# Prologue of a fused LoRA and fake-quantisation kernel: transposing DMAs in place of TensorE turns, and low halves on GpSimd

## The chip, the cores and the metric

One core of one Trainium2 chip runs the kernel. The metric is device microseconds (us) from the first to the last instruction of one launch, as the median of three runs.

## What is computed

The input `x` has 64 requests, 32 heads (or time steps) and 512 channels. Four stages follow one another, each a conditional layer plus a feed-forward layer:

```python
# stage 0: long convolution along the 512 channels, one kernel per head, mask, layer norm,
# int8 fake-quantised linear layer (w1), GELU, int8 fake-quantised linear layer (w3), residual
K = 2 * einsum('hn,hnl->hl', Ct, exp(P)).real
y = causal_conv(x, K) + x * D;  y = y * (arange(512) < length)
v = gelu(fake_quant(layernorm(y)) @ fake_quant(w1).T + b1)
x1 = x + fake_quant(v) @ fake_quant(w3).T + b3
# stage 1: base layer + top-2 of 8 LoRA experts, then a bit-plane weight W2 (8 positive, 8 negative masks)
x2 = x1 + lora_moe(x1) @ W2.T
# stage 2: each request's own LoRA adapter (32 slots), then a layer with 8 attention-weighted experts
c = x2 @ Wc.T + b + own_adapter(x2);  x3 = x2 + expert_layer(c)
# stage 3: per-request 32x32 map over the heads, then a linear layer with merged LoRA weights
out = per_request_map(x3) @ W3.T + bias
```

`fake_quant` divides by the row's largest magnitude over 127, rounds, clips to [-127, 127] and multiplies back.

## The kernel before

The 2048 rows of 512 are worked in four chunks (`NCH`) of 8 heads, 512 rows each; a chunk is four row tiles `j` of 128 rows. Wide matmuls are done in fp16 with every value split into a high and a low half (three passes of the PE), so each weight that is loaded is split once: ScalarE writes the high half (`split_hi`), VectorE the low half (`w_lo`). The int8 layers use integers in bf16, which are exact.

Every engine has its instructions in an order written out by hand, and semaphores join them. After the **prologue** come `pair(0, 1, opening=True)`, then `pair(1, 2)` and `pair(2, 3)` in a loop, then `pair(3, None)` and the last projection. A `pair(c, cn)` does stages 1 and 2 of chunk `c` and stage 0 of chunk `cn` side by side. The prologue builds what is needed first, and does stage 0 of chunk 0:

- the convolution kernels of heads 0 to 7: `factors(0)` on VectorE, `kernels(0)` on the PE, a write to memory (`write_kernels`, L301), and a read back as sliding windows (`load_toeplitz`, L274) into the tile `toeplitz`, two tiles deep;
- `w2`: the bit-plane weight, from 4 MB of masks; `m1(k, m)`: its product with the stage 1 base weight, four banks `k` of four steps; `bw`; `adapters(n)`: the adapters' gathered A matrices;
- the int8 weights w1 and w3: `weight_scale(i)` (L783), `rounded_weight(i)` on ScalarE (L442), `clipped_weight(i)` (L791), then `turned_weight(i)` on the PE (L1183) and `integer_weight(i)` from PSUM on ScalarE (L449);
- for the four row tiles of chunk 0: `conv` (PE, L1276), `masked` (VectorE, L811 to L815), the reciprocal deviation on GpSimd (`norms_of`, L364, L366), `norm` and the scale (VectorE, L825, L826, L818 to L820), rounding (`t1`, ScalarE, L496), clipping to bf16 (`first_clip1`, L832), `turn1` (four PE matmuls with an identity) and `dq1` (ScalarE, PSUM to `qT`, L534), `g1` (the first int8 layer), `scaled` (L857), the bias on GpSimd (`bias_of`, L372), GELU, `gelu_max` (L818), `t2`, `first_clip2`, `turn2`, `dq2`, and when all four are there `g2` (the second int8 layer), `x1_sum` (L867, L868) and `x1_low` (L887). The pair's first matmul needs `x1_low` of the first quarter.

In the loop the rows of later chunks are already turned by transposing DMAs (`turn_rows`, L280), not by the PE. In the opening pair VectorE also makes the eight low halves of the own-adapter B rows, 128x512 each (`adapter_rows_lo`, L1077): three before `gates`, two behind it, three behind `x2`. ScalarE makes their high halves (`adapter_rows_hi`, L487). The rows were gathered from memory by GpSimd behind its biases (L386). `own_adapter` and `own_adapter_low` (L946) follow on VectorE, and the PE waits for the latter.

The SP queue issues, in this order: parameters and `x`; w1; the four mask loads; three rows broadcast to 128 partitions (gamma, beta, bias); the kernels' write, `toeplitz` 0 and 1; the stage 1 base weight `wcn`; w3; `toeplitz` 2 and 3 (they wait for the convolutions that free the tile); small weights; `WqkT` and `WcT` once the w1 and w3 tiles are free; the write of the other heads' kernels; two more weights; then the loads of chunk 1.

## Time and profile before

| | us |
|---|---|
| median of three runs | 453.08 (452.77 to 455.25) |
| the profiled execution, its own time | 455.86 |
| its span, first to last instruction | 454.0 |
| PE busy (of the span) | 410.5 (90%) |
| VectorE busy | 337.3 (74%) |
| ScalarE busy | 181.0 (40%) |
| GpSimd busy | 84.8 (19%) |
| first matmul of the opening pair | 97.41 |

The span is 1.86 us shorter than the execution's own time, and that is 2.8 us above the median. A busy share is an average over the stages: the prologue up to 97.4 us, the opening pair up to 171, the loop up to 324.4 and the rest have different limits, so each must be read by itself. Idle time of an engine costs only where another engine, and in the end the last instruction, waits for it.

### The profile page before, as it was taken

The page shows a single profiled execution, that of the slowest core. Times are in us where ns is not written, and L with a number is a line of the kernel's source. Part 1 is how long each engine was busy: PE and PEld are TensorE (multiplying, and loading weights), DVE is VectorE, ACT ScalarE, POOL GpSimd, SP SyncE. Part 2 cuts the span into 40 slices and gives each one's busy share as a digit, 9 for nine tenths or more (in the row PEclk, how much of TensorE's full clock was granted, in tenths as well). Part 3 has the DMA queues.
Part 4 walks back from the last instruction along what each step waited for, and adds up shares of the span by engine and source line. Part 5 has one row for each costly group of instructions (what it writes and reads, how often), then busy time and mean ns, then how long its engine had stood idle before and what let it go on. Part 6 is the DMA issues. An engine that isn't in the chain of part 4 may idle for free.

```text
span 454.0 us, 7901 instructions
## 1 busy us (share of the span) xinstructions
PE 410.5 (90%) x3080; PEld 218.5 (48%) x3080; DVE 337.3 (74%) x761; ACT 181.0 (40%) x289; POOL 84.8 (19%) x92
## 2 busy tenths in 40 slices
PE   0469959789997999999999999999999999999995
PEld 0336523346455554545555454645544555344441
DVE  7895496787899967779885959987697944456564
ACT  3756525647226553121665312276231153221111
POOL 0000148100320310012040001125730000033433
PEclk9986976999998999999999999999999999999998
DMA  7966814281101114120012420111330000087762
GB/s 238 421 214 239 239 65 121 64 287 58 56 1 25 25 35 151 47 95 13 15 24 53 155 80 35 24 23 27 82 124 0 1 3 0 2 162 175 150 162 92
DMA packets 48813, 42.94 MB, mean 95 GB/s; under 512 B 32752, under 2 KB 34832, under 8 KB 48144
## 3 DMA queue, kind: packets, MB, share of 16 engines
q1 hardware_dynamic: 47632, 40.18, 30.1%
q0 software_dynamic: 1152, 2.36, 2.0%
q8 instruction: 19, 0.31, 0.3%
q14 instruction: 10, 0.08, 0.1%
HBM read 30.92 MB, written 4.28 MB: 78 GB/s over the span
## 4 chain that ended last, share of the span: by engine, by line
PE 67%; DVE 22%; ACT 5%; issue 4%; DMA 0%; POOLq 0%; POOL 0%; DVEq 0%
PE out L1168 34%; PE row L1168 8%; PE row L1276 7%; PE misc L1168 6%; PE row L1161 4%; PE out L1161 3%; DVE mid L867 2%; DVE mid L868 2%; DVE small L818 1%; ACT mid L515 1%; PE turned L1168 1%; DVE mid L978 1%; DVE row_tiles L826 1%; DVE row_tiles L825 1%; PE out L1183 1%
## 5 line engine op out<-in xcount | busy, mean ns | idle before, releaser
L1168 PE MATMUL out<-mid,M 128*128 128x512 f16 x192 | 44.3, 379 | 1.8 <-DVE mid L887 1.6
L1168 PE MATMUL row<-row_tiles,X 128*128 128x512 f16 x192 | 44.4, 379 | 1.1 <-DVE X L983 1.1
L496 ACT ACTIVATE row_tiles<-row_tiles,cst,small 128x512 f32<-128x512 f32 x32 | 25.9, 809 | 46.1 <-DVE small L820 45.7
L364 POOL TENSOR_TENSOR small<-small,cst 128x1 f32<-128x1 f32 x16 | 7.3, 454 | 193.1 <-DVE small L815 193.1
L1168 PE MATMUL out<-Wqk,mid 128*128 128x512 f16 x192 | 42.9, 379 | 0.4 <-DVE mid L951 0.2
L1168 PE MATMUL out<-mid,Wc 128*128 128x512 f16 x192 | 42.8, 379 | 0.0
L1168 PE MATMUL out<-mid,Wf 128*128 128x512 f16 x192 | 42.7, 379 | 0.0
L400 POOL TENSOR_TENSOR mid<-mid,gamma_row 128x512 f32<-128x512 f32 x16 | 20.3, 1270 | 95.7 <-DVE mid L1147 95.7
L1276 PE MATMUL row<-toeplitz,x_in_chunk 128*64 128x512 f32 (+3 forms) x256 | 37.3, 445 | 0.0
L372 POOL TENSOR_TENSOR row_tiles<-row_tiles,b_row 128x512 f32<-128x512 f32 x16 | 21.0, 1318 | 68.7 <-DVE row_tiles L857 68.6
L1168 PEld LDWEIGHTS row<-row_tiles,X 128*128 128x128 f16 x192 | 18.5, 98 | 24.7 <-DVE X L983 2.1
L1168 PEld LDWEIGHTS out<-mid,M 128*128 128x128 f16 x192 | 17.9, 98 | 25.4 <-DVE mid L887 3.4
L1168 PEld LDWEIGHTS out<-Wqk,mid 128*128 128x128 f16 x192 | 18.6, 98 | 23.4 <-DVE mid L951 1.5
L1168 PEld LDWEIGHTS out<-mid,Wc 128*128 128x128 f16 x192 | 18.3, 98 | 21.8 <-DVE mid L927 0.6
L1168 PEld LDWEIGHTS out<-mid,Wf 128*128 128x128 f16 x192 | 18.6, 98 | 20.8
L1276 PEld LDWEIGHTS row<-toeplitz,x_in_chunk 128*64 128x64 f32 x256 | 17.4, 139 | 21.0 <-issue 18.7
L1139 DVE SCALAR_TENSOR_TENSOR toeplitz<-row,toeplitz 128x512 f16<-128x512 f32 x16 | 11.0, 690 | 20.1 <-ACT toeplitz L649 20.1
L649 ACT ACTIVATE toeplitz<-row 128x512 f16<-128x512 f32 x16 | 9.6, 597 | 40.6 <-PE row L1168 40.6
L1201 PE MATMUL out<-small,M 32*128 32x64 f16 x128 | 7.5, 235 | 18.1 <-ACT M L424 15.4
L818 DVE TENSOR_REDUCE small<-row_tiles 128x1 f32<-128x512 f32 x32 | 21.8, 682 | 1.2 <-ACT row_tiles L500 0.7
L515 ACT ACTIVATE mid<-mid 128x512 f16<-128x512 f32 x16 | 10.1, 630 | 30.6 <-DVE mid L868 30.6
L1161 PE MATMUL row<-w1q,qT 128*128 128x512 bf16 x64 | 18.7, 428 | 2.1 <-ACT qT L534 2.1
(257 smaller groups left out, 771.3 us busy)
## 6 DMA issues: line engine op xcount, KB each, us to landing
toeplitz<-s_kernels SPq DMA_DIRECT2D x16, 512.0 KB, 4.0
x_in_chunk<-xT SPq DMA_DIRECT2D x16, 256.0 KB, 3.5
out<-mid SPq DMA_DIRECT2D x16, 256.0 KB, 2.6
X<-w SPq DMA_DIRECT2D x2, 1024.0 KB, 9.6
mid<-masks_p SPq DMA_DIRECT2D x2, 1024.0 KB, 13.1
mid<-masks_n SPq DMA_DIRECT2D x2, 1024.0 KB, 15.5
Wf<-AsN SPq DMA_DIRECT2D x1, 1024.0 KB, 7.7
X<-Wc SPq DMA_DIRECT2D x1, 1024.0 KB, 8.0
```

The source lines that it names most:

```text
L372: G.tensor_tensor(YM[:, j, :], YM[:, j, :], bb1[:, :], ALU.add).then_inc(sem["v_ready"], 1)
L400: G.tensor_tensor(osb[:, t % 4, :], osb[:, t % 4, :], bb3[:, :], ALU.add).then_inc(sem["rows_biased"], 1)
L496: A(YM[:, j, :], YM[:, j, :], Id, bias=magic, scale=scale[:, j:j + 1]).then_inc(done, 1)
L515: A(xhl[:, 0, o, :], x1T[:, o, :], Cp, scale=SX1).then_inc(sem["x1_hi"], 1)
L649: A(phl[:, t % 2, 0, :], YB[t % 2][:, :], Cp, scale=1.0 / SW).then_inc(sem["p_hi"], 1)
L818: link(V.tensor_reduce(am[:, j:j + 1], YM[:, j, :], AX.X, ALU.max, apply_absolute_value=True))
L867: link(STT(x1T[:, o, :], (YB[0], YB[1], U, TB)[o][:, :], wsc[:, 4 + o:5 + o], SB, Mu, Mu))
L868: STT(x1T[:, o, :], x1T[:, o, :], vec[:, V_B3 + o:V_B3 + o + 1], xTc[:, o, :], A, A).then_inc(sem["x1_ready"], 1)
L1139: STT(phl[:, t % 2, 1, :], YB[t % 2][:, :], 1.0 / SW, phl[:, t % 2, 0, :], Mu, Su).then_inc(sem["p_lo"], 1)
L1161: return P.matmul(o, lhsT, rhs, start=start, stop=stop)
L1168: last = P.matmul(o, lhsT(a), rhs(b), start=start and n == 0, stop=stop and n == NP)
L1276: last = P.matmul(YB[j % 2][64 * s:64 * s + 64, 0:D - 128 * k], xTc[:, k, n:n + B], toep[:, j % 2, s, 128 * k:D], start=k == 0, stop=k == ...
```

## The change

The prologue is ordered anew on every engine and in the SP queue.

- **Weights w1 and w3**: ScalarE writes the clipped integers as bf16 into a scratch tile (`wint`), and four transposing DMAs each bring them to `w1q` and `w3q`. The eight groups of PE turns and the copies from PSUM are gone.
- **First rows**: `first_clip1` and `first_clip2` now clip on both sides in fp32, ScalarE subtracts the rounding constant and writes bf16 (`i1`, `i2`), and `turn_rows(0, ...)` turns them by DMA, as in the loop. `turn1`, `turn2`, `dq1`, `dq2` are gone.
- **Toeplitz windows** of tiles 2 and 3 go to tiles that are still free (`qT`, `w3q`), so all four are issued in a row.
- **SP order**: masks before w1; the three broadcast rows behind the toeplitz loads; WcT, WqkT behind the last turn of rows.
- **Adapters, convolutions, `m1`, `g1`** are interleaved otherwise on the PE; `weight_scale(1)` comes after the third norm.
- **Own-adapter rows**: ScalarE scales the eight gathered rows in place ahead of the first `x1_hi` (`adapter_rows_scaled`), writes their high halves in the opening pair as before, and GpSimd subtracts the eight low halves. VectorE's `adapter_rows_lo` is gone.

```diff
+        first_toep = [toep[:, 0], toep[:, 1]] + [w[:, :, :].rearrange("p k n -> p (k n)").bitcast(fp32).rearrange(
+            "p (s n) -> p s n", s=2) for w in (qT, w3q)]
+        wint = [mid(4 * i, 4, bf16).rearrange("p (o n) -> p o n", o=KD) for i in range(2)]
...
             def load_toeplitz(c, pairs, first=False):
                 for j in pairs:
-                    if not first or j >= 2:
+                    if not first:
                         sp.wait_ge(sem["y_ready"], c * NJ + (j - 1))
                     src = bass.AP(ktoe.tensor, (c * HC + 2 * j) * KPAD, [[1, 128], [KPAD, 2], [1, D]])
-                    sp.dma_start(toep[:, j % 2, :, :], src).then_inc(sem["toep"][j % 2], 16)
-            def turn_rows(c, ready):
-                for j in range(NJ):
+                    if first:
+                        sp.dma_start(first_toep[j], src).then_inc(sem["toep" if j < 2 else "first_toep"][j % 2], 16)
+                    else:
+                        sp.dma_start(toep[:, j % 2, :, :], src).then_inc(sem["toep"][j % 2], 16)
+            def turn_rows(c, ready, tiles=range(NJ)):
+                for j in tiles:
                     sp.wait_ge(ready, c * NJ + (j + 1))
                     sp.dma_start_transpose(qT[:, :, 128 * j:128 * j + 128], YQ[:, j % 2, :]).then_inc(
                         sem["turned"][j % 2], 16)
...
-            sp.dma_start(w1n, w1.rearrange(kp, p=128)).then_inc(ld["w1"], 16)
             for i in range(2):
                 half = slice(16 * i, 16 * i + 16)
                 sp.dma_start(planes[:, 0, half], masks_p[:, half]).then_inc(sem["masks"][i], 16)
                 sp.dma_start(planes[:, 1, half], masks_n[:, half]).then_inc(sem["masks"][i], 16)
-            for i, dst in enumerate((gam, bet, bb1)):
-                sp.dma_start(dst[:, :], rows[i:i + 1, :].to_broadcast([128, D])).then_inc(ld["rows"], 16)
+            sp.dma_start(w1n, w1.rearrange(kp, p=128)).then_inc(ld["w1"], 16)
             def write_kernels(heads, n, done):
                 sp.wait_ge(sem["k_final"], n)
                 sp.dma_start(ktoe[heads, 0:D].rearrange("h (q r) -> q h r", r=RN), Ksb[:, heads]).then_inc(done, 16)
+            def turn_weight(i):
+                for o in range(KD):
+                    sp.wait_ge(sem["wq_int"], 4 * i + o + 1)
+                    sp.dma_start_transpose((w1q, w3q)[i][:, :, 128 * o:128 * o + 128], wint[i][:, o, :]
+                                           ).then_inc(sem["wq_turned"][i], 16)
             write_kernels(first, 1, sem["kd_written"])
             sp.wait_ge(sem["kd_written"], 32)
-            load_toeplitz(0, (0, 1), first=True)
+            load_toeplitz(0, range(NJ), first=True)
+            for i, dst in enumerate((gam, bet, bb1)):
+                sp.dma_start(dst[:, :], rows[i:i + 1, :].to_broadcast([128, D])).then_inc(ld["rows"], 16)
             sp.dma_start(wcn, Wc1.rearrange(kp, p=128)).then_inc(ld["wcn"], 16)
             sp.dma_start(w3n, w3.rearrange(kp, p=128)).then_inc(ld["w3"], 16)
-            load_toeplitz(0, (2, 3), first=True)
+            turn_weight(0)
             sp.dma_start(bl1, Bl1.rearrange(kp, p=128)).then_inc(ld["bl1"], 16)
-            sp.dma_start(a1s, A1T.rearrange(kp, p=128)).then_inc(ld["a1"], 16)
-            sp.dma_start(Wrf[:, :, :], WrT.rearrange(kp, p=128)).then_inc(ld["wr"], 16)
-            sp.dma_start(a2s, A2T.rearrange(kp, p=128)).then_inc(ld["a2"], 16)
-            sp.wait_ge(sem["wq_tr"], KD)
+            sp.dma_start(a1s, A1T.rearrange(kp, p=128)).then_inc(ld["small"], 16)
+            sp.dma_start(Wrf[:, :, :], WrT.rearrange(kp, p=128)).then_inc(ld["small"], 16)
+            sp.dma_start(a2s, A2T.rearrange(kp, p=128)).then_inc(ld["small"], 16)
+            turn_rows(0, sem["clip1"])
+            turn_rows(0, sem["clip2"], (0, 1))
+            turn_weight(1)
+            turn_rows(0, sem["clip2"], (2, 3))
+            sp.dma_start(stage[1], WcT.rearrange(kp, p=128)).then_inc(ld["wc"], 16)
             sp.dma_start(stage[0], WqkT.rearrange(kp, p=128)).then_inc(ld["wqk"], 16)
-            sp.wait_ge(sem["wq_tr"], 2 * KD)
-            sp.dma_start(stage[1], WcT.rearrange(kp, p=128)).then_inc(ld["wc"], 16)
             write_kernels(rest, 2, sem["k_rest_written"])
             sp.wait_ge(sem["m1_ps"], KD)
...
-            pl.wait_ge(sem["idx_ready"], 2)
+            pl.wait_ge(sem["idx_ready"], 1)
             pl.wait_ge(sem["w2_ps"], KD)
             for j in range(NJ):
                 bias_of(0, j)
                 for g in (2 * j, 2 * j + 1):
                     pl.indirect_dma_start(bgs[:, g], None, Bs, bass.IndirectOffsetOnAxis(ap=bidx[:, g:g + 1], axis=0)
                                           ).then_inc(sem["bg_gathered"], 16)
+            for g in range(HC):
+                pl.wait_ge(sem["bg_scaled_hi"], HC + g + 1)
+                G.tensor_tensor(BG[:, 1, g, :], bgs[:, g], BG[:, 0, g, :], ALU.subtract).then_inc(sem["bg_lo"], 1)
...
-            def integer_weight(i):
-                for o in range(KD):
-                    act.wait_ge(sem["wq_tr"], 4 * i + o + 1)
-                    bank = TURNED[i][o]
-                    A((w1q, w3q)[i][:, :, 128 * o:128 * o + 128], bank[:, :].rearrange("p (k n) -> p k n", k=KD),
-                      Id, bias=nmagic).then_inc(sem["wq_drained"], 1)
+            def integer_weight(i, outs=range(KD)):
+                for o in outs:
+                    act.wait_ge(sem["wq_clipped"], 4 * i + o + 1)
+                    A(wint[i][:, o, :], (w1n, w3n)[i][:, o, :], Id, bias=nmagic).then_inc(sem["wq_int"], 1)
...
+            kernels(0)
+            act.wait_ge(sem["w2_bits"], 1)
+            w2_rows(0), w2_rows(1), w2_rows(2), w2_rows(3)
+            for n in range(8, 12):
+                adapters(n)
+            rounded_weight(0)
+            for n in range(12, 16):
                 adapters(n)
             integer_weight(0)
...
+            def adapter_rows_scaled():
+                act.wait_ge(sem["bg_gathered"], 16 * HC)
+                for g in range(HC):
+                    A(bgs[:, g], bgs[:, g], Cp, scale=SW).then_inc(sem["bg_scaled_hi"], 1)
             def adapter_rows_hi():
-                act.wait_ge(sem["bg_gathered"], 16 * HC)
                 act.wait_ge(sem["kd_written"], 32)
                 act.wait_ge(sem["k_rest_written"], 16)
+                act.wait_ge(sem["bg_scaled_hi"], HC)
                 for g in range(HC):
-                    A(BG[:, 0, g, :], bgs[:, g], Cp, scale=SW).then_inc(sem["bg_hi"], 1)
+                    A(BG[:, 0, g, :], bgs[:, g], Cp).then_inc(sem["bg_scaled_hi"], 1)
...
+            def integer_row(j, slot_free, clipped, done):
+                if slot_free:
+                    act.wait_ge(sem["turned"][j % 2], slot_free)
+                act.wait_ge(clipped, j + 1)
+                A(YQ[:, j % 2, :], YM[:, j, :], Id, bias=nmagic).then_inc(done, 1)
+            def i1(j):
+                integer_row(j, j >= 2 and turned_rows(0, 0, j - 2), sem["clipped1"], sem["clip1"])
+            def i2(j):
+                integer_row(j, turned_rows(0, 0, j + 2) if j < 2 else turned_rows(0, 1, j - 2), sem["clipped2"], sem["clip2"])
...
-            integer_weight(1)
+            t1(0, 0)
+            waves(1, rest)
+            i1(0)
+            act.wait_ge(sem["sw_ps"], 1)
+            A(sw1[:, :], U[:, :], Cp).then_inc(sem["sw_row"], 1)
+            t1(0, 1), i1(1)
             m1_hi(0)
-            t1(0, 0), t1(0, 1), dq1(0, 0)
-            t1(0, 2), dq1(0, 1)
+            t1(0, 2), i1(2)
             t1(0, 3)
-            dq1(0, 2), gelu(0, 0), dq1(0, 3), gelu(0, 1), t2(0, 0), gelu(0, 2), t2(0, 1)
+            rounded_weight(1)
+            i1(3)
             m1_hi(1)
-            dq2(0, 0), gelu(0, 3), dq2(0, 1), t2(0, 2)
+            gelu(0, 0), t2(0, 0), gelu(0, 1), i2(0), t2(0, 1)
+            integer_weight(1, (0, 1))
+            gelu(0, 2)
+            m1_hi(2)
+            i2(1)
+            integer_weight(1, (2, 3))
+            gelu(0, 3), t2(0, 2), i2(2)
+            t2(0, 3)
             act.wait_ge(sem["bw_ps"], 1)
             A(BW[:, 0, :], U[:, :], Cp, scale=SM1).then_inc(sem["bw_hi"], 1)
-            t2(0, 3)
-            m1_hi(2)
-            dq2(0, 2), kernels(1), dq2(0, 3), kernels(2)
+            i2(3)
             m1_hi(3)
+            kernels(1), kernels(2)
             split_hi(0), split_hi(1)
             row_scales(0)
+            adapter_rows_scaled()
...
+            def first_clip(j, ready, done):
+                v.wait_ge(ready, j + 1)
+                TS(YM[:, j, :], YM[:, j, :], MAGIC - QMAX, MAGIC + QMAX, ALU.max, ALU.min).then_inc(done, 1)
...
-                    w_lo(2), adapter_rows_lo(0, 3)
+                    w_lo(2)
                 if not with_next:
                     scaled_lora()
                 gates(c)
-                if opening:
-                    adapter_rows_lo(3, 5)
...
+            masked(0, 0), masked(0, 1)
             v.wait_ge(ld["rows"], 48)
+            norm(0, 0)
+            for i in range(KD):
+                step(TS(gx[:, i, :], ident, wsc[:, i:i + 1], None, Mu))
+            own()
+            V.memset(nothing, 0.0).then_inc(sem["sw_diag"], 1)
+            masked(0, 2), first_clip1(0), norm(0, 1), masked(0, 3), first_clip1(1), norm(0, 2)
+            weight_scale(1)
+            first_clip1(2), norm(0, 3)
+            m1_low(0)
+            scaled(0, 0), first_clip1(3), scaled(0, 1)
             clipped_weight(1)
+            factors(1, rest, T - HC)
+            gelu_max(0, 0), scaled(0, 2), gelu_max(0, 1), first_clip2(0), scaled(0, 3)
             m1_low(1)
+            first_clip2(1), gelu_max(0, 2)
+            first_clip2(2), gelu_max(0, 3)
+            m1_low(2)
+            first_clip2(3)
             v.wait_ge(sem["bw_hi"], 1)
             STT(BW[:, 1, :], U[:, :], SM1, BW[:, 0, :], Mu, Su).then_inc(sem["bw_lo"], 1)
+            m1_low(3)
             kernel_skip(1, rest)
+            w_lo(0), w_lo(1)
...
+            for n in range(8, 12):
+                adapters(n)
             pe.wait_ge(sem["k_copied"], 1)
+            conv(0, 0, True), conv(0, 1, True)
+            for n in range(12, 16):
+                adapters(n)
+            conv(0, 2, True), conv(0, 3, True)
             weight_scales()
+            m1(0, 0), m1(0, 1), m1(0, 2), m1(0, 3)
+            g1(0, 0, True)
+            m1(1, 0), m1(1, 1)
+            g1(0, 1, True)
+            m1(1, 2), m1(1, 3)
+            g1(0, 2, True)
+            m1(2, 0), m1(2, 1)
             g1(0, 3, True)
+            m1(2, 2), m1(2, 3), bw(0), bw(1), bw(2), bw(3), m1(3, 0), m1(3, 1), m1(3, 2), m1(3, 3)
+            kernels(1), kernels(2)
+            row_scales(0)
             pe.wait_ge(sem["sw_row"], 1)
             g2(0, 0, True), g2(0, 1)
```

## Rows read from the trace of the kernel before

**Rows 1.** Busy time by stage: us, then each engine's busy us, clock, DMA.
```profile
44.00:97.40 53.40, 42.85 (x224) 20.98 (x221) 38.68 (x83) 26.57 (x43) 18.93 (x20) 0.87 0.47 142
97.40:171.00 73.60, 70.64 (x583) 39.40 (x584) 64.11 (x145) 37.75 (x55) 11.05 (x12) 0.98 0.18 53
```
**Rows 2.** Timeline of the opening pair, 125 to 140.
```profile
125.57 1.89 DVE L1077 SCALAR_TENSOR_TENSOR BG<-mid,BG 128x512 f16<-128x512 f32 x3
...
139.08 1.11 PE L1168 MATMUL out<-mid,BG 128*128 128x64 f16 x32 [2.95 <-DVE mid L946]
```
**Rows 3.** The chain that ended last: start us, us, what.
```profile
66.30 0.61 ACT qT L534
...
82.49 1.68 DVE Wc L714
...
85.81 0.61 DVE small L818
```
**Rows 4.** Timeline of VectorE: start us, us, instruction.
```profile
40.77 2.29 DVE L783 TENSOR_REDUCE small<-X 128x4 f32<-128x2048 f32 x1 [5.42 <-DMA X<-w]
...
48.41 0.74 DVE L825 SCALAR_TENSOR_TENSOR row_tiles<-row_tiles,small,gamma_row 128x512 f32<-128x512 f32 x1
...
56.68 0.69 DVE L811 TENSOR_TENSOR row_tiles<-row,length_mask 128x512 f32<-128x512 f32 x1 [5.63 <-PE row L1276]
...
58.24 0.73 DVE L825 SCALAR_TENSOR_TENSOR row_tiles<-row_tiles,small,gamma_row 128x512 f32<-128x512 f32 x1
...
60.78 0.41 DVE L832 TENSOR_SCALAR row_integers<-row_tiles 128x512 bf16<-128x512 f32 x1
...
74.86 0.67 DVE L818 TENSOR_REDUCE small<-row_tiles 128x1 f32<-128x512 f32 x1
...
87.75 0.43 DVE L832 TENSOR_SCALAR row_integers<-row_tiles 128x512 bf16<-128x512 f32 x1
```
**Rows 5.** Page: DMA issues, count, KB each, median us from issue to landing.
```profile
X<-Wc SPq DMA_DIRECT2D x1, 1024.0 KB, 8.0
...
b_row<-rows SPq DMA_DIRECT2D x1, 256.0 KB, 18.2
...
s_kernels<-BG SPq DMA_DIRECT2D x1, 48.0 KB, 2.9
...
s_kernels<-BG SPq DMA_DIRECT2D x1, 16.0 KB, 6.4
```
**Rows 6.** Issues of the SP queue in order of time.
```profile
22.82 0.34 SPq L301 DMA_DIRECT2D s_kernels<-BG  x1
```
**Rows 7.** Busy time in two stretches; the last column is GB/s.
```profile
16.00:24.00 8.00, 5.64 (x95) 4.76 (x96) 6.97 (x27) 4.40 (x9) 0.00 (x0) 1.00 1.01 417
...
30.00:34.00 4.00, 2.71 (x43) 2.35 (x44) 3.93 (x7) 4.00 (x8) 0.00 (x0) 0.62 0.94 240
```
**Rows 8.** Groups by line from 44 to 97: busy us, mean ns, idle before.
```profile
L386 POOL DMA_INDIRECT mid<-Bs,small x8 | 8.1, 1012 | 1.9 <-issue 1.9
...
L372 POOL TENSOR_TENSOR row_tiles<-row_tiles,b_row 128x512 f32<-128x512 f32 x4 | 5.5, 1378 | 1.9 <-DVE row_tiles L857 1.9
...
L857 DVE SCALAR_TENSOR_TENSOR row_tiles<-row,small,sw_row 128x512 f32<-128x512 f32 x4 | 3.0, 749 | 4.0 <-PE row L1161 4.0
```
**Rows 9.** The transposing DMAs of the loop: issue ns, then us to landing.
```profile
L280 SPq DMA_TRANSPOSE qT<-row_integers x24: 1188/1190/1292, 137.1 to 323.4; - x24
...
DMA to landing us min/median/max: 2.4/2.5/3.2
```
**Rows 10.** Timeline of the PE: the first convolution of chunk 1.
```profile
108.75 4.53 PE L1276 MATMUL row<-toeplitz,x_in_chunk 128*64 128x512 f32 x32
```
**Rows 11.** Busy time in single us; the third number from the end is the clock.
```profile
31.00:32.00 1.00, 0.71 (x13) 0.68 (x14) 0.97 (x2) 1.00 (x3) 0.00 (x0) 0.50 1.03 240
...
140.00:141.00 1.00, 1.00 (x29) 1.00 (x26) 0.97 (x2) 0.97 (x2) 0.00 (x0) 0.61 0.36 77
```
**Rows 12.** Timeline, 66 to 68: VectorE beside a GpSimd bias.
```profile
66.95 1.63 DVE L826 SCALAR_TENSOR_TENSOR row_tiles<-row_tiles,small,beta_row 128x512 f32<-128x512 f32 x1
```

181 lines of the change are left out of this document (40 added, 141 removed).

## The prediction, made before the changed kernel was run

> **What bounds the kernel now.** I read the busy time by stage first. From 97.4 us on the PE is the bound: of the 73.6 us of the opening pair it idles 3.0, and 2.95 of these are one gap [rows 1, 2]. Before 97.4 nothing is full: between 44 and 97.4 the PE idles 10.6 us of 53.4, VectorE 14.7, and the clock averages 0.87 [rows 1]. So a prologue that is shorter by one us should end the kernel one us earlier, and later stages matter only at that one gap.
>
> The chain that ended last shows why the prologue is long [rows 3]: it hops through PE turns, ScalarE copies to `qT`, and the second kernel's `factors` on VectorE (82.49 to 85.81, 3.3 us), which stand in front of the last two `gelu_max`/clip steps. VectorE's own timeline gives marks to measure against [rows 4]: it scans w3 at 40.77, starts `norm(0, 0)` at 48.41, has to wait for `conv(0, 2)` until 56.68, starts `gelu_max(0, 0)` at 74.86 and the last clip at 87.75; the pair's first matmul comes at 97.41.
>
> **Part 1: the data come earlier.** The kernels' write was issued at 22.82 and landed 6.4 us later, at 29.2, and only then could the windows be loaded [rows 5, 6]; the other write, into an empty queue, took 2.9. It had the masks, w1 and 0.79 MB of broadcast rows ahead of it. The rows go behind: at 417 GB/s [rows 7] that is 1.9 us less, so the write has nearly an empty queue and lands at 22.8 + 3.2 = 26.0. The four window loads are 2.1 MB at the 240 GB/s of such loads [rows 7], 8.7 us, with 1.1 us to start: 35.8. The rows follow, 0.79 MB in 2 to 3 us: they land at 39.0. w1 behind the masks ends where the masks did, less the 1.9: 25. VectorE can then do `weight_scale(0)`, the 24 heads' angles, the clips and the two `masked` by 39, all ahead of the rows. GpSimd needs the rows too, since its first wait is for them, and its two small operations take 0.95. So `norm(0, 0)` starts at 40.0, 8.4 us earlier than at 48.41. This is the largest term.
>
> **Part 2: VectorE from `norm(0, 0)` to `gelu_max(0, 0)`.** Its new order contains four norms of 2.54 (58.24 to 60.78), two `masked` of 1.56 (56.68 to 58.24), the scan of w3 with its two small steps, 2.6 [rows 4], eight clips of 0.35 to 0.4 (3.0), two `scaled` of 0.7 [rows 8], one `m1_low` of 0.6, the diagonal, 1.0, and `factors`, 3.3 [rows 3]: 10.2 + 3.1 + 2.6 + 3.0 + 1.4 + 0.6 + 1.0 + 3.3 = 25.2, and 0.3 of waits, 25.5. Before, the same stretch took 74.86 - 48.41 = 26.4. It is 0.9 shorter although `factors` moved in, because the wait for `conv(0, 2)` is gone. `gelu_max(0, 0)` starts at 65.5. What could stall VectorE here is hidden: `conv(0, 2)` and `(0, 3)` have their own tiles and end near 41 and 44; the row turns go 1.19 us of issue and 2.5 to landing [rows 9] where the PE turned and ScalarE copied in 0.61 [rows 3], and `g1(0, 0)` runs at 49, `g1(0, 1)` at 53, while `scaled(0, 0)` is reached at 58.6. If that cover were gone, each us of a turn would cost one.
>
> **Part 3: to the last clip.** GpSimd now paces: a bias of 1.38 and two gathers of 1.25 with their issue [rows 8] make 3.9 per tile, from `scaled(0, 0)` at 58.6; the last bias ends at 71.7. ScalarE has four more instructions here, the integer copies of w3, and reaches `gelu(0, 3)` at 75.1. Then `gelu`, `t2(0, 2)`, clip, `gelu_max(0, 3)`, `t2(0, 3)`, clip: 0.6 + 0.7 + 0.4 + 1.0 + 0.9 + 0.5 = 4.1, the last clip at 79.2. That is 13.7 for what took 12.9: 0.8 lost.
>
> **Part 4: to the first matmul of the pair.** `i2(0, 3)` ends at 79.9. The SP queue is in order and has four turns of w3 (from 75.2) and the turn of row tile 2 in front, 5 x 1.19 [rows 9], so the last turn is issued at 81.1 and lands at 83.7. `g2(0, 0)` takes 0.9, two `x1_sum` and one `x1_low` are five VectorE passes of 0.7 to 0.75, 3.7: 88.3. It took 9.7 and now takes 9.1, 0.6 gained. ScalarE's eight new passes (`adapter_rows_scaled`, 0.54 each, 4.3) begin at 81.9 and end at 86.2, when `x1_sum(0, 0)` is just done; `x1_low(0, 0)` stands behind `x1_sum(0, 1)` on VectorE anyway, so they cost nothing; without the late turns they would cost up to 4.3. Behind the last turn SP brings 5.3 MB up to and with the windows and `x` of chunk 1, from 82.4 on: 95 at 417 GB/s, 104 at 240, 97 if only the windows are slow [rows 7]. `conv(1, 0)` needs them 11.3 us into the pair (108.75 less 97.41) [rows 10], at 101.7: hidden, by 5 us or so, and at the slow end 2 to 3 us would show.
>
> But the PE now has nothing but `row_scales` between 75.3 and 83.7. When the PE resumed at 31.3 after a pause its clock was at 0.50, and after the gap of 2.95 it fell in the us from 140 [rows 11], that is from 2.4 to 1.2 GHz. So I take most of the four `g2` at half rate: 3.8 us of work become about 5.9, and the pair is 2.1 later, at 90.4. Bounds: 0, if the clock holds, and 3.8, if all four are slow.
>
> Prologue: 8.4 + 0.9 - 0.8 + 0.6 - 2.1 = 7.0 us.
>
> **Part 5: the opening pair.** The PE's gap of 2.95 ends with `own_adapter_low`, and VectorE runs without a pause before it; three of the removed low halves, 1.89 less 0.09 of overlap, are in that run [rows 2]. So the gap shrinks by 1.8, to 1.15, and the fall of the clock behind it, part of four us at 1.2 GHz, worth 1.6 [rows 11], should go too: 3.4. The other five low halves lay beside PE work. GpSimd's eight subtractions are of the bias's size, 1.3 to 1.6 [rows 8], 10 to 13 us beginning 6.4 us into the pair; its next duty, the deviation of `masked(1, 0)`, comes behind `gated_low`, and `norm(1, 0)` wants it only after `x2` and two more `masked`. A half us is taken off for the shared work. 2.9 us.
>
> Sum: 7.0 + 2.9 = 9.9. The profiled execution took 455.86 (span 454.0 and 1.86 around it), the median 453.08; the same gain gives 446.0 and 443.2. I predict **443.2 us**.
>
> **Rivals.**
> *The clock holds* (0.10): the rows show falls behind two pauses, not that every pause brings one. Then 2.1 come back: 441.
> *GpSimd holds VectorE up* (0.13). Beside a bias one VectorE pass took 1.63 in place of 0.75 [rows 12]. If each of the eight subtractions costs 0.9 and they fall on `gates`, 7.2 less 0.9 of slack would be lost behind it; half of them probably meet waits, so 3: 446. The Trainium skill, GPSIMD Engine Reference, Specifications, states that GpSimd's SBUF interfaces are shared with VectorE and contend with its instructions of two SBUF inputs; by that rule `w_lo(2)` and `w_lo(3)` are held as well, and the trace's one long pass is of this kind.
> *The turns are slow beside bulk loads* (0.14); this is the one that ends slower. The 2.5 us were seen in a quiet queue; a load of 1 MB among others took 8.0 [rows 5, 9]. All eight row turns lie in the chain through the two-deep tile: at 5 us to landing the pair starts 2.4 later, at 8 us 7.7, at 10 us 13.7 later. From about 9 us the change loses: 453 and more. For it: w3 and small weights are in the queue with the first turns, gathers with the last. Against it: the last turns see no loads ahead. The Trainium skill, DMA: Bandwidth & Descriptors, Rules for kernel authors, says that all queues run on the same 16 engines and interleave; by that, turns would share the rate, not wait for whole loads.
> *The rows come late* (0.10). Everything in part 2 hangs on them. Issued last of a pile they took 18.2 us [rows 5]; at that they land at 46 and 7 us are lost, 450; at 49 nothing is left. Less lies ahead of them now.
>
> **Numbers.** The forecast has 0.53, with 439.5 to 447. To hold 8 in 10 the range reaches from 438 to 451, which takes in the clock, GpSimd, and turns up to 8 us. A difference under 0.5% (2.3 us) can't be told from none. Faster: 0.53 + 0.10 + 0.13 and 0.08 of the last two, 0.84; same 0.07; slower 0.09.
>
> **What would show it.** The write lands near 26 and `norm(0, 0)` starts near 40; `gelu_max(0, 0)` near 65.5; last clip near 79; first matmul of the pair near 90, with the clock at half from about 81; turns land in 2.5 to 3.2 us; the opening pair has a PE gap near 1 us and the stages after it last as before. Wrong, if rows land behind 42, if turns take over 5 us, or if `gates` stretches.

## The result: 0.9% faster, about a third of the forecast gain

The changed kernel took 449.84 us (median of 7 runs, 448.68 to 450.52) where the kernel before took 452.77 (7 runs beside them, 452.0 to 455.25). The ratio is 0.9913, 95% interval 0.9885 to 0.9941: 3.9 us by the ratio, 2.9 by the medians, where 9.9 were forecast. The direction and the range (438 to 451) held; the size did not. The kernel before has two kinds of executions: of the 61 that were timed beside the kernels of this document, 40 took 451.9 to 453.2 us and 21 took 454.9 to 455.9, none between, and the recorded one, 455.86, is of the longer kind.

What the profile after shows, against the marks of the forecast (us):

| Mark | Before | Forecast | After |
|---|---|---|---|
| Kernels' write landed, next issue on SP | 29.20 | 26.0 | 26.98 |
| `norm(0, 0)` | 48.41 | 40.0 | 38.87 |
| `gelu_max(0, 0)` | 74.86 | 65.5 | 65.68 |
| Last clip | 87.75 | 79.2 | 78.66 |
| Last turn landed, `g2(0, 0)` starts | 92.17 | 83.7 | 84.43 |
| First matmul of the opening pair | 97.41 | 90.4 | 90.39 |
| Length of the opening pair | 80.29 | 77.4 | 81.27 |

The length of the opening pair is from its first matmul to the first matmul of the next one, 97.41 to 177.70 before and 90.39 to 171.66 after. So the prologue ended where it was forecast, to a tenth of a us (on the way there, errors of about 1 us cancel), and what went wrong lies in the last line and in one thing that the table can't show.

The stages of [rows 1] in the changed kernel:

```profile
44.00:97.40 53.40, 37.65 (x161) 16.93 (x160) 42.74 (x78) 34.37 (x56) 17.58 (x17) 0.87 0.66 178
97.40:171.00 73.60, 70.19 (x583) 38.12 (x581) 61.51 (x137) 35.49 (x54) 21.08 (x20) 0.98 0.21 57
```

In the second stretch GpSimd (the fifth engine) is busy 21.08 us instead of 11.05, VectorE 61.51 instead of 64.11. VectorE's timeline in the changed kernel, the rows that answer to [rows 4]: `norm(0, 0)`, `gelu_max(0, 0)` and the last clip.

```profile
38.87 0.75 DVE L849 SCALAR_TENSOR_TENSOR row_tiles<-row_tiles,small,gamma_row 128x512 f32<-128x512 f32 x1
...
65.68 0.68 DVE L842 TENSOR_REDUCE small<-row_tiles 128x1 f32<-128x512 f32 x1
...
78.66 0.43 DVE L870 TENSOR_SCALAR row_tiles<-row_tiles 128x512 f32<-128x512 f32 x1 [0.29 <-ACT row_tiles L518]
```

The PE's timeline of the changed kernel around the pair's start. A number in brackets at a line's end is the PE's idle time before it:

```profile
90.39 7.93 PE L1189 MATMUL out<-mid,M 128*128 128x512 f16 x36
...
108.98 0.66 PE L1331 MATMUL misc<-cst,mid 128*128 128x128 f32 x4 [2.71 <-DVE mid L939]
109.47 3.79 PE L1189 MATMUL out<-mid,M 128*128 128x512 f16 x9
...
133.42 2.96 PE L1189 MATMUL out<-mid,BG 128*128 128x64 f16 x96
```

The old gap of 2.95 us before the product with `BG` [rows 2] is gone. A new one of 2.71 stands 24 us ahead of it, before `turn_ranks`, and the 9 matmuls behind that take 3.79 us. The gap ends with VectorE's L939, the last step of `gates`. The same stretch of VectorE and GpSimd in the changed kernel:

```profile
96.81 10.62 POOL L404 TENSOR_TENSOR BG<-mid,BG 128x512 f16<-128x512 f32 x8 [22.00 <-ACT BG L509]
```

```profile
96.25 2.29 DVE L1116 SCALAR_TENSOR_TENSOR Wc<-X,Wc 128x2048 f16<-128x2048 f32 x1 [1.11 <-ACT Wc L491]
101.20 0.17 DVE L916 SCALAR_TENSOR_TENSOR small<-misc,small 128x16 f32<-128x16 f32 x1 [2.67 <-PE turned L1189]
...
102.47 0.45 DVE L925 TENSOR_TENSOR small<-small 128x4 f32<-128x4 f32 x1
102.85 0.16 DVE L927 CAST small<-small 128x8 f32<-128x8 uint32 x1
103.04 1.04 DVE L928 TENSOR_TENSOR small<-cst,small 128x32 f32<-128x32 f32 x1
104.00 0.18 DVE L929 TENSOR_TENSOR small<-cst,small 128x32 f32<-128x32 f32 x1
104.10 1.13 DVE L931 TENSOR_SCALAR small<-small 128x4 f32<-128x4 f32 x1
...
105.48 0.87 DVE L933 TENSOR_SCALAR small<-small 128x4 f32<-128x4 f32 x1
106.38 1.07 DVE L934 TENSOR_TENSOR small<-small 128x4 f32<-128x4 f32 x1
...
108.51 0.41 DVE L939 TENSOR_TENSOR mid<-turned,small 128x256 f32<-128x256 f32 x1
```

Four operations on 4 to 32 columns, 0.16 to 0.19 us each before, take 0.87 to 1.13 while GpSimd runs its eight subtractions (96.81 to 107.43); `gates` takes 7.72 us, 101.20 to 108.92, where it took 4.05.

Taken one by one, GpSimd's eight passes begin at 96.81, 99.52, 100.63, 101.75, 102.86, 103.99, 105.17 and 106.29 and end at 107.43. The first took 2.74 us, the seven others 1.14 to 1.22. Each VectorE operation that was held ends within 0.1 us behind the end of a pass: L925 at 102.92, L928 at 104.08, L931 at 105.23, L933 at 106.35, L934 at 107.45. The CAST and L929, right behind a held one, keep their length. And `w_lo(2)`, the pass of 2048 columns that began at 96.25, ahead of GpSimd, has its usual 2.29 us: there GpSimd's first pass is the long one.

### The profile page after: what moved, and what is told of

It is laid out like the page before. It is cut to its first block, busy times and chain, and to the rows that moved or that the text cites. A ratio compares the mean times of both kernels' runs of the same rounds, so it can differ in the third digit from the quotient of the medians.

```text
span 448.0 us, 7784 instructions
## 1 busy us (share of the span) xinstructions
PE 400.0 (89%) x3016; PEld 210.1 (47%) x3016; DVE 338.6 (76%) x752; ACT 186.2 (42%) x297; POOL 95.9 (21%) x100
## 4 chain that ended last, share of the span: by engine, by line
PE 60%; DVE 24%; ACT 7%; issue 5%; DMA 2%; SPq 1%; POOL 1%; POOLq 0%; DVEq 0%; ACTq 0%
PE out L1189 32%; PE row L1189 8%; PE row L1280 6%; PE misc L1189 6%; PE row L1182 3%; DVE mid L891 2%; DVE mid L890 2%; DVE small L842 2%; ACT mid L537 1%; PE turned L1189 1%; DVE mid L1001 1%; DVE row_tiles L850 1%; SPq L310 1%; DVE row_tiles L849 1%; DMA qT<-row_integers 1%
## 5 line engine op out<-in xcount | busy, mean ns | idle before, releaser
L1189 PE MATMUL out<-mid,M 128*128 128x512 f16 x192 | 46.0, 390 | 0.3
L1280 PE MATMUL row<-toeplitz,x_in_chunk 128*64 128x512 f32 (+3 forms) x224 | 33.4, 452 | 3.1 <-issue 3.1
L1280 PEld LDWEIGHTS row<-toeplitz,x_in_chunk 128*64 128x64 f32 x224 | 16.0, 141 | 21.5 <-issue 19.2
L1182 PE MATMUL row<-w1q,qT 128*128 128x512 bf16 x64 | 16.8, 394 | 7.7 <-DMA qT<-row_integers 7.3
L537 ACT ACTIVATE mid<-mid 128x512 f16<-128x512 f32 x16 | 10.1, 630 | 30.7 <-DVE mid L891 30.7
L552 ACT ACTIVATE mid<-mid 128x512 f16<-128x512 f32 x16 | 10.0, 630 | 23.2 <-DVE mid L954 23.2
```

The source lines that it names most:

```text
L537: A(xhl[:, 0, o, :], x1T[:, o, :], Cp, scale=SX1).then_inc(sem["x1_hi"], 1)
L552: A(xhl[:, 0, o, :], x1T[:, o, :], Cp).then_inc(sem["x2_hi"], 1)
L1182: return P.matmul(o, lhsT, rhs, start=start, stop=stop)
L1189: last = P.matmul(o, lhsT(a), rhs(b), start=start and n == 0, stop=stop and n == NP)
L1280: last = P.matmul(YB[j % 2][64 * s:64 * s + 64, 0:D - 128 * k], xTc[:, k, n:n + B], (first_toep[j] if first else toep[:, j % 2])[:, s, 128 ...
```

## The experiments

Two theories at first. **T**: the prologue gained what was forecast against the recorded execution, but that execution was a long one; and GpSimd's subtractions slow `gates`, which the PE waits for. **R**: the low halves are harmless, and the loss in the opening pair comes from something else in the change. Eleven further kernels and one repeat were run. Every ratio is to the kernel before, run beside them; "pair" is the length of the opening pair, "BG" the time from its first matmul to the product with `BG`, both from the profile of that run.

| Run | Median us | Ratio, 95% interval | First matmul | gates | BG | Pair |
|---|---|---|---|---|---|---|
| before, recorded execution | 455.86 | | 97.41 | 4.05 | 41.67 | 80.29 |
| e0 before again | 452.83 | | 94.73 | 4.05 | 41.67 | 79.95 |
| the changed kernel | 449.84 | 0.9885 to 0.9941 | 90.39 | 7.72 | 43.03 | 81.27 |
| e1 low halves on VectorE | 448.34 | 0.9838 to 0.9907 | 90.49 | 4.05 | 41.68 | 79.94 |
| e2 before, low halves moved | 455.75 | 1.0031 to 1.0083 | 95.20 | 6.80 | 43.41 | 81.68 |
| e3 low halves behind gates | 447.31 | 0.9823 to 0.9892 | 89.80 | 4.06 | 40.59 | 78.84 |
| e4 wait filled | 448.78 | 0.9853 to 0.9923 | 89.53 | 8.02 | 43.32 | 81.57 |
| e5 turns interleaved | 448.65 | 0.9852 to 0.9923 | 87.61 | 8.28 | 44.64 | 82.89 |
| e6 rows before | 452.07 | 0.9934 to 0.9984 | 91.40 | 7.71 | 43.02 | 81.28 |
| e7 five and three | 446.55 | 0.9808 to 0.9875 | 90.35 | 4.06 | 39.87 | 78.12 |
| e8 = e7 and e5 | 444.13 | 0.9756 to 0.9818 | 87.57 | 4.05 | 39.87 | 78.14 |
| e9 = e8 and filled | 444.01 | 0.9753 to 0.9814 | 87.15 | 4.06 | 39.88 | 78.13 |
| e10 w3 scanned first | 459.21 | 1.0121 to 1.0170 | 99.48 | 8.28 | 43.58 | 81.83 |
| e11 windows in two | 454.69 | 1.0035 to 1.0062 | 96.07 | 7.97 | 43.27 | 81.52 |

(The first two times are of single executions.)

### e0: the kernel before, once more

No edit.

> The kernel before, unchanged, profiled once more. Theory: the one profiled execution that the forecast's sum was made against (455.86 us) was a long one; a usual one is 452.5 us long, and the 3 us between them lie in the prologue (first matmul of the opening pair at 94.5 us instead of 97.4), in stretches at the half clock. Rival: the 3 us lie in the pairs or behind them, and the prologue ends at 97.4 in every execution; then the prologue's gain of 7.0 us is real between usual executions too, and 3 us of it were lost later.

Measured: 452.83 us, span 451.0. First the recorded execution of before in windows (us, busy us and instructions of PE, its weight loads, VectorE, ScalarE, GpSimd, then the granted clock, the DMA share, GB/s), and two lines of its PE; then the same of the repeat.

```profile
31.00:41.00 10.00, 9.71 (x86) 7.60 (x88) 4.48 (x13) 8.40 (x16) 0.00 (x0) 0.50 0.91 297
...
66.00:70.00 4.00, 3.31 (x9) 1.11 (x6) 3.86 (x8) 0.99 (x3) 3.08 (x3) 0.50 0.02 4
70.00:74.00 4.00, 3.31 (x10) 1.57 (x10) 1.52 (x4) 3.05 (x4) 3.52 (x4) 0.50 0.43 131
```

```profile
39.02 5.60 PE L1276 MATMUL row<-toeplitz,x_in_chunk 128*64 128x512 f32 x32
...
139.08 4.39 PE L1168 MATMUL out<-mid,BG 128*128 128x64 f16 x96 [2.95 <-DVE mid L946]
```

```profile
31.00:41.00 10.00, 9.30 (x92) 7.27 (x94) 4.55 (x13) 8.45 (x16) 0.00 (x0) 0.66 0.89 299
...
66.00:70.00 4.00, 3.93 (x10) 1.56 (x10) 3.86 (x8) 0.82 (x2) 3.49 (x4) 0.50 0.12 17
70.00:74.00 4.00, 3.31 (x15) 1.52 (x15) 2.32 (x5) 3.58 (x5) 3.53 (x4) 0.98 0.53 162
```

```profile
39.07 4.67 PE L1276 MATMUL row<-toeplitz,x_in_chunk 128*64 128x512 f32 x32
...
94.73 7.93 PE L1168 MATMUL out<-mid,M 128*128 128x512 f16 x36 [1.63 <-DVE mid L887]
...
136.40 2.97 PE L1168 MATMUL out<-mid,BG 128*128 128x64 f16 x96 [2.96 <-DVE mid L946]
...
149.58 1.02 PE L1161 MATMUL row<-w1q,qT 128*128 128x512 bf16 x4 [0.39 <-DVE row_tiles L857]
```

The work is the same, instruction by instruction; the clock was at its lower level (0.50, 1.2 GHz) for longer in the recorded execution. The first convolution took 0.9 us more there, and the second slow stretch ended near 75.4 instead of 70.1, which put 1.8 us between the same instructions. That is 2.7 of the 3.0 us. The repeat has such stretches too, only shorter: by single us the clock was down from 31.0 to 41.2 and from 61.7 to 75.4 in the recorded execution, from 32.6 to 39.4 and from 63.3 to 70.1 in the repeat. Its 452.83 us is of the shorter kind, which is two thirds of the executions. So a usual execution of before starts its pair at 94.7 (read from this one repeat), not 97.4, and the prologue's gain between usual executions is 94.73 - 90.39 = 4.3 us. After the opening pair both versions take the same: 451.0 - 174.68 = 276.3 and 448.0 - 171.66 = 276.3. Hence 4.3 - 1.3 = 3.0 us, which is what the medians show.

A second thing stands in the last lines. In the repeat the clock holds through the gap of 2.96, and the `BG` product takes 2.97 us; in the recorded execution it fell, and the product took 4.39. But 13 us later the PE waits 0.39 for VectorE in the repeat and not at all in the recorded execution, the product between takes 8.25 us instead of 7.93, and at 170.12 the PE waits 0.40 more for a turn of rows. The pair is 0.34 us shorter, not 1.4.

### e1, e2, e3: whose work slows the gates

e1 takes the part back:

```
-                    w_lo(2)
+                    w_lo(2), adapter_rows_lo(0, 3)
...
                 gates(c)
+                if opening:
+                    adapter_rows_lo(3, 5)
...
-                    w_lo(4)
+                    adapter_rows_lo(5, HC), w_lo(4)
```

with `adapter_rows_scaled` and the loop on GpSimd out, and `scale=SW` back in `adapter_rows_hi`.

> The changed kernel with the own-adapter low halves back on VectorE, in one pass each at their old places, and without ScalarE's scaling pass over the rows. Theory (GpSimd's eight subtractions slow VectorE's small operations of the gates): the gates take 4.1 us again instead of 7.7, the wait before the ranks' turn falls from 2.7 to under 0.7 us, the gap of 3 us before the own adapter's product comes back, and the two nearly cancel: opening pair 79 to 80.5 us against 81.3, time 448.5 to 450. Rival (the gates are slowed by ScalarE's passes or by the loads on SP's queue): the gates stay above 6.5 us and the time is 450.5 or more, since the three passes before the gates come on top.

e2 does the part alone, in the kernel before (the loop on GpSimd, `adapter_rows_scaled` behind `row_scales(0)`, no `adapter_rows_lo`).

> The kernel before with one part of the change: low halves subtracted on GpSimd, behind ScalarE's scaling pass; prologue as before. Theory: the gates go from 4.1 to 7.5 us, the gap of 3 us before the own adapter's product goes, opening pair 81 to 82 us from 80.3, time 0.5 to 2 us over before. Rival (this part is worth what was forecast, and the loss comes from elsewhere in the change): gates under 5 us, opening pair 77 to 78, time 2 to 3 us under before.

e3 adds one line to the changed kernel:

```
+            pl.wait_ge(sem["hg_ready"], 1)
             for g in range(HC):
                 pl.wait_ge(sem["bg_scaled_hi"], HC + g + 1)
```

> The changed kernel with one wait more: GpSimd starts its eight subtractions when the gates are done. Theory: the gates take 4.1 us, the subtractions (10.6 us) end before 121 us, ahead of the own adapter's product, and lie beside passes of VectorE that are long and have slack; opening pair 77.5 to 79 us, time 446 to 448. Rival (the subtractions slow whatever VectorE does beside them by as much): gates 4.1 us but masked rows, x2 and low halves later by 3 us together, opening pair 80.5 to 81.5, time within 0.7 us of the changed kernel.

Measured: e1 448.34, e2 455.75, e3 447.31 us. The PE's timeline of e1:

```profile
106.30 0.66 PE L1328 MATMUL misc<-cst,mid 128*128 128x128 f32 x4
106.80 2.10 PE L1186 MATMUL out<-mid,M 128*128 128x512 f16 x9
...
132.17 2.97 PE L1186 MATMUL out<-mid,BG 128*128 128x64 f16 x96 [2.96 <-DVE mid L959]
```

The new gap is gone, the 9 matmuls take 2.10 instead of 3.79, and the old gap of 2.96 is back. VectorE in e2, where the prologue is the old one and still the small operations are held:

```profile
108.96 0.99 DVE L912 TENSOR_TENSOR small<-small 128x4 f32<-128x4 f32 x1
109.88 1.20 DVE L914 CAST small<-small 128x8 f32<-128x8 uint32 x1
111.11 1.11 DVE L915 TENSOR_TENSOR small<-cst,small 128x32 f32<-128x32 f32 x1
```

GpSimd's passes end at 112.16 there, and so do the long operations. The PE in e2:

```profile
95.20 5.08 PE L1176 MATMUL out<-mid,M 128*128 128x512 f16 x15 [2.95 <-DVE mid L897]
...
114.55 0.66 PE L1353 MATMUL misc<-cst,mid 128*128 128x128 f32 x4 [1.78 <-DVE mid L926]
```

VectorE and PE in e3:

```profile
114.22 0.99 DVE L951 TENSOR_TENSOR mid<-mid 128x512 f16<-128x512 f32 x1
...
115.73 1.04 DVE L951 TENSOR_TENSOR mid<-mid 128x512 f16<-128x512 f32 x1
```

```profile
105.61 0.66 PE L1332 MATMUL misc<-cst,mid 128*128 128x128 f32 x4
...
130.39 2.97 PE L1190 MATMUL out<-mid,BG 128*128 128x64 f16 x96 [1.57 <-DVE mid L970]
```

e3 keeps ScalarE's scaling, all loads and all eight subtractions, and only starts them at 104.75 instead of 96.81: the gates take 4.06 and 2.4 us of the pair are back. So R falls, and what counts is that GpSimd works beside `gates`. Beside 512-column passes the same eight cost little: two took 0.99 and 1.04 instead of 0.68, and the gap before `BG` is 1.57. The rival of e3 (the slowing goes wherever the passes go) fails. e1's pair and gates are where T put them, and its time is 0.2 us under T's range. e2 has the slow gates of T, but loses 2.8 us, more than the 2 that T allowed, and it loses them elsewhere: its new gap is 1.78 us, the gap before `BG` is 1.15 instead of 2.96, and these two cancel. What is left is a second cost that the changed kernel hides. ScalarE's scaling passes run from 89.55 to 93.81 in front of the first `x1_hi`, and the PE's idle time before the pair is 2.95 instead of 1.63, with a slower first product behind it (9.62 instead of 7.93), 3.0 us together. In the changed kernel they lie under the wait for the last turn, as the forecast said.

### e7: sharing the low halves

```
+        LOW = 5
...
+            pl.wait_ge(sem["hg_ready"], 1)
+            for g in range(LOW, HC):
...
-                    w_lo(2)
+                    w_lo(2), adapter_rows_lo(0, 3)
...
                 gates(c)
+                if opening:
+                    adapter_rows_lo(3, LOW)
```

ScalarE scales in place only the last three rows, which go to GpSimd.

> The changed kernel with the low halves shared out: VectorE makes five, three before the gates and two behind them, where it would wait for PE and ScalarE anyway; GpSimd makes the last three, starting when the gates are done; ScalarE scales only these three rows. Theory: gates 4.1 us, VectorE loses nothing to the five and at most 0.5 us to the three, the gap before the own adapter's product falls under 1.3 us, opening pair 78.0 to 78.5 us, time 446 to 447. Rival (the five cost VectorE what they take, 3.2 us): opening pair 79.5 or more, time 448.5 or more.

Measured: 446.55 us, pair 78.12. The PE's timeline:

```profile
106.16 0.66 PE L1340 MATMUL misc<-cst,mid 128*128 128x128 f32 x4
...
130.22 2.97 PE L1198 MATMUL out<-mid,BG 128*128 128x64 f16 x96 [1.15 <-DVE mid L971]
```

The gap before `BG` is 1.15 us, the very number of Part 5, and the pair is 1.83 shorter than the repeat of before (1.8 forecast). VectorE does five low halves in time in which it waited anyway, and GpSimd's three passes (4.2 us) lengthen only two of these five (2.25 us in place of 1.28), in time that VectorE would wait. Against the changed kernel 3.15 us are won: that is what the eight subtractions, where they had been put, cost against this sharing.

### e4, e5, e8, e9: the wait for the last turn

e4 puts twelve products that nothing uses on the PE behind `row_scales(0)`; e5 reorders SP:

```
-            turn_rows(0, sem["clip2"], (0, 1))
-            turn_weight(1)
+            turn_rows(0, sem["clip2"], (0,))
+            turn_weight(1, (0, 1))
+            turn_rows(0, sem["clip2"], (1,))
+            turn_weight(1, (2, 3))
             turn_rows(0, sem["clip2"], (2, 3))
```

> The changed kernel with twelve idle products of 512 columns put on PE between the row scales and the g2 products; they write a bank that g2 overwrites. Theory (the clock falls because PE has nothing to do while the last turn lands, and the slow g2 products are the price): the granted clock is 1.00 when g2 starts at 84.4 us, the four g2 take 3.7 us instead of 6.0, the pair's first matmul comes at 88 to 89 us instead of 90.4, time 1 to 2.3 us under the changed kernel. Rival (the clock is already down before the wait, and the fill itself runs at half rate until it ends): the fill ends at 84 to 85, g2 still takes over 5 us, time within 0.7 us of the changed kernel.

> The changed kernel with the turns of w3 issued in two twos, around the turn of row tile 1, instead of four in a row behind it. Theory (the SP queue, in order at 1.2 to 1.3 us an issue, sets when the last row turn goes out): the last turn is issued at 80.1 instead of 81.8 and lands by 82.7, g2 starts at 82.7 instead of 84.4, time 1.2 to 1.8 us under the changed kernel. Rival (ScalarE's scaling passes from 82.2 to 86.4 then stand in front of x1_hi, or the clock stays lower for longer): g2 starts earlier, but the pair's first matmul is less than 0.5 us earlier.

Measured: 448.78 and 448.65 us. The clock in e4:

```profile
79.00:80.00 1.00, 0.95 (x6) 0.44 (x5) 0.82 (x2) 0.93 (x3) 0.00 (x0) 1.00 0.76 142
...
85.00:86.00 1.00, 1.00 (x5) 0.45 (x4) 0.46 (x1) 1.00 (x3) 0.00 (x0) 0.79 0.96 203
86.00:88.00 2.00, 2.00 (x6) 0.68 (x5) 1.93 (x4) 1.06 (x2) 0.00 (x0) 0.50 0.98 326
```

The fill ran at the full rate and was over after 2.5 us; 2.8 us without work were left, and the clock fell in the middle of g2, at about 85.6 (0.79 is the mean of that us). From the start of g2 to the pair it took 5.1 us instead of 6.0. Neither theory: the fill put the fall off and didn't prevent it. The pair starts 0.9 us earlier. (The two executions differ a little ahead of the fill as well: the PE stood 1.25 us before `row_scales` here and 2.97 in the changed kernel, whose clock fell at about 78.9.)

In e5 SP issued the last turn at 79.14 instead of 81.8, and the PE shows:

```profile
87.61 7.93 PE L1191 MATMUL out<-mid,M 128*128 128x512 f16 x36 [0.67 <-DVE mid L912]
...
106.76 1.12 PE L1333 MATMUL misc<-cst,mid 128*128 128x128 f32 x4 [3.27 <-DVE mid L941]
107.67 4.05 PE L1191 MATMUL out<-mid,M 128*128 128x512 f16 x9
```

The pair starts 2.8 us earlier. 2.0 of them lie between the last clip and the pair, a little more than T said. The other 0.8 are there before the first turn, at `norm(0, 0)` (38.07 instead of 38.87), and are luck of this execution: its kernels' write landed 0.7 earlier, at 26.26. (Its first convolution took 4.66 us instead of 6.22, but e3, where it took 6.22, is 0.54 earlier at `norm(0, 0)` with windows issued 0.51 earlier, so the clock is not needed for it.) The pair is 1.6 longer: `gates` takes 8.28 us, and the clock falls for longer behind a gap of 3.27. Of the 2.8 us, 1.2 arrive. The earlier start is not what lengthens `gates`: GpSimd begins 6.42 us and `gates` 10.81 us into the pair in both kernels. In the six kernels that have all eight passes beside `gates` and the new prologue, it took 7.71 to 8.28 us; which of the small operations fall between two passes differs. Two kernels put e5's turns together with e7's sharing, the second with a longer fill:

> The sharing of the low halves (five on VectorE, three on GpSimd behind the gates) together with the interleaved turns. With GpSimd out of the way of the gates, theory: the 2 us that the interleaved turns give to the prologue are no longer lost in the opening pair; first matmul of the pair at 87.6 to 88.5 us, pair 78.1 long, time 444.3 to 445.5. Rival (an earlier pair meets something else that stays where it was, such as the windows and x of chunk 1 behind 5 MB of loads): conv of chunk 1 waits, pair over 79.5, time within 0.7 us of the sharing alone (446.5).

> The same with sixteen idle products of 512 columns on PE between the row scales and g2 (they write a bank that g2 overwrites), so that PE has at most 1 us without work before g2. Theory (pause first, clock second): granted clock 1.00 from 79 us on through g2, the four g2 in 3.7 us, pair's first matmul at 86.5 to 87.5, time 0.7 to 1.5 us under the same kernel without the fill. Rival (x1_hi stands behind ScalarE's passes and VectorE's sums, so the pair does not start earlier though g2 ends earlier; or the clock falls anyway): less than 0.5 us.

Measured: e8 444.13, e9 444.01 us. e8 has the pair's start of e5 (87.57) and the pair's length of e7 (78.14). By the medians the two are worth 5.7 us together, and 1.2 and 3.3 alone. The PE in e9, with 16 products in the fill:

```profile
82.28 1.89 PE L1193 MATMUL row<-qT,w3q 128*128 128x512 bf16 x8
...
87.15 7.93 PE L1200 MATMUL out<-mid,M 128*128 128x512 f16 x36 [1.26 <-DVE mid L914]
```

Here the clock stayed at 1.00 from 76 to 92, g2 took 3.6 us, and yet the PE then stands 1.26 us for VectorE's `x1_low`. From the start of g2 to the pair it is 4.87 us against 6.17 in e8, so 1.3 us in the traces. The medians differ by 0.1, within their intervals. This execution of e9 was 0.9 us later than e8's already at `norm(0, 0)` (38.67 against 37.80), which hides most of the 1.3 in the traces, but why the medians of six runs each don't show it is open. By the time, the rival of e9 (less than 0.5 us) is right; by the trace, it is half right: the clock held, but VectorE is next in line, and keeps the other us.

### e6, e10, e11: what made the data come earlier

e6 puts the three broadcast rows back ahead of the kernels' write, e10 moves `weight_scale(1)` back ahead of `masked(0, 0)`, and e11 loads the windows of `conv(0, 2)` and `(0, 3)` behind `Wc` and w3.

> The changed kernel with the three broadcast rows issued at their old place, ahead of the kernels' write and its windows. Theory (the write waits for whatever lies ahead of it in the queue; this is the forecast's largest term): the write lands 1.5 to 2.5 us later, the first conv starts at 32.5 to 33.5 us instead of 31.0, and the pair's first matmul is 1 to 2.5 us later, time 1 to 2.5 us over the changed kernel. Rival (the new order's worth lies elsewhere, in the four windows loaded at once and in w1 behind the masks): conv and pair start within 0.5 us of the changed kernel's.

> The changed kernel with one step of VectorE's order put back: the scan of w3 stands ahead of the first masked rows, as before, and not behind the third norm. Theory (the forecast's largest term, 8.4 us of earlier data, comes mainly from this: VectorE no longer waits for the last of the bulk loads before it touches the rows): w3 lands at 45 us in the changed kernel, so norm(0, 0) starts at 50 to 51 instead of 38.9, later passes are 2.6 us fewer, and the pair's first matmul comes 7 to 9 us later, 97.5 to 99.5; time 456.5 to 459. Rival (the waits further on, for turns and GpSimd, absorb most of it): pair less than 4 us later, time under 454.

> The changed kernel with the windows of conv(0, 2) and conv(0, 3) loaded behind Wc and w3, as before, instead of with the first two; their own tiles and all orders of the engines stay. Theory (2 MB ahead of them make them late, and VectorE's order has masked(0, 2) right behind norm(0, 0)): conv(0, 2) at 45 to 48 us instead of 38, VectorE waits 3 to 5 us, the rows land 2 us earlier, pair's first matmul 2 to 4 us later, time 452 to 454. Rival (the loads share the rate, or the wait falls together with waits that are there anyway): pair within 1 us of the changed kernel's 90.4.

Measured: e6 452.07, e10 459.21, e11 454.69 us. In e6 the windows were issued at 28.08 instead of 26.98 and the pair started 1.0 later. (In the changed kernel and the nine others with its order up to there they were issued at 25.89 to 27.09, median 26.6.) The median of e6 is 2.2 over the changed kernel's, and of its twelve times (450.14 to 453.46) only one lies within the changed kernel's 448.68 to 450.52; the profiled one, 450.87, was the second fastest of them. So the rows' place is worth 1.0 us in the one trace and 2.2 by the medians, both within T's range, and where the difference lies is open. VectorE in e10:

```profile
43.88 2.29 DVE L818 TENSOR_REDUCE small<-X 128x4 f32<-128x2048 f32 x1 [9.07 <-DMA X<-w]
...
49.57 0.75 DVE L849 SCALAR_TENSOR_TENSOR row_tiles<-row_tiles,small,gamma_row 128x512 f32<-128x512 f32 x1
```

VectorE waits 9.07 us for w3, `norm(0, 0)` starts 10.7 later, the pair 9.1 later (99.48), and the time is 9.4 over the changed kernel's, 0.2 over T's range. VectorE in e11:

```profile
42.07 0.06 DVE L1125 MEMSET small<- 128x1 f32 x1
47.70 0.69 DVE L836 TENSOR_TENSOR row_tiles<-row,length_mask 128x512 f32<-128x512 f32 x1 [5.57 <-PE row L1281]
```

There `conv(0, 2)` starts at 43.12 instead of 38.12, VectorE waits 5.57 for it, and the pair starts 5.7 later, more than the 2 to 4 expected: in this execution, the longest of the five, the whole wait arrives. By the medians it is 4.85. Of the parts tried, the order of VectorE and the windows loaded together carry the prologue's gain: taken back alone, each costs more than the 4.3 us that the whole prologue gained. The place of the rows is worth 1 to 2 us.

## Why the forecast was right about the start and wrong about the sum

**What bounds the kernel.** Right. In every run the stages behind the opening pair took the same, and every us of the pair's start arrived in the end, as long as the pair kept its length.

**Part 1, data earlier (8.4).** `norm(0, 0)` came at 38.87 for a forecast of 40.0, 9.5 earlier. The mechanism was right, and two errors on the way cancelled, which is luck: the write landed at 26.98 for 26.0, the last windows at 35.8 as forecast, the rows at 37.9 for 39.0. The text gave most room to the queue ahead of the write; e6 shows 1.0 us for it in the trace, e10 and e11 show 9.1 and 5.7 for the two other edits. These are more than the whole gain together, so they can't be added.

**Parts 2 to 4.** `gelu_max(0, 0)` 65.68 for 65.5, last clip 78.66 for 79.2, last turn landed and g2 started at 84.43 for 83.7, pair 90.39 for 90.4. The eight turns of rows landed 2.4 to 4.2 us after their issue (median 3.3), so that rival (0.14) is out, as is that of late rows (0.10): `b_row` landed at 37.9. The clock fell, at about 78.9 for a forecast of 81, and was back near 89; the four g2 took 5.9 us, as forecast. From the start of g2 to the pair it was 6.0 us where the forecast's marks give 6.7, and that made good the last turn, which landed 0.7 late: luck again. Only the price of the fall was too high: by the traces of e8 and e9 it costs 1.3 us of the 2.1, since VectorE takes over as the next wait, and the medians of the two show no gain.

**The base of the sum.** The first failure. "The profiled execution took 455.86 (span 454.0 and 1.86 around it), the median 453.08; the same gain gives 446.0 and 443.2." The same gain does not carry over: 2.7 us of the 7.0 were half-rate stretches in the prologue, at 31 to 41 and 62 to 75, that are that much shorter in a usual execution of before (e0). Against its usual execution the prologue gained 4.3. The prologue's sum could be exact against one execution and 2.7 us off for the kernel.

**Part 5, the opening pair (2.9).** The second failure, and the larger one. Its terms against the runs:

| Term | Forecast | Measured | Where |
|---|---|---|---|
| Gap before `BG`, 2.95 to 1.15 | +1.8 | +1.8 | e7 |
| Clock behind that gap | +1.6 | +0.3 | e0 |
| GpSimd's subtractions | -0.5 | -3.1 | changed kernel against e7 |
| Sum | +2.9 | -1.0 | 80.29 to 81.27 |

"A half us is taken off for the shared work" is the step that failed. It looked for what is queued behind GpSimd's passes, and found enough time there; it did not price what stands beside them on VectorE. That price was worked out further down, as a rival: "7.2 less 0.9 of slack would be lost behind it; half of them probably meet waits, so 3: 446", with a chance of 0.13. The loss was 3.1, by that mechanism: four small operations held for 0.7 to 1 us more than usual, and a fifth for 0.3, make the 3.67 of `gates`, less nearly 1 of slack, 2.71 of idle PE, and the clock falls behind it, 3.79 us instead of 2.10 for 9 matmuls, 1.7; the gap of 1.15 that e7 still has is then covered. That the rival's sum comes to 3 as well is partly luck: it had neither the clock nor the covered gap in it. Which operations are held follows one pattern: only those that read two operands from SBUF (L928, L934; L951 in e3) and the plain one-input ones (CAST 1.20 in e2, TENSOR_SCALAR 1.13), and of these only the ones that begin while a pass of GpSimd runs; MAX8, FIND_INDEX8, RECIPROCAL and the operations with one input in PSUM (L916; L955 in e3) keep their length. The Trainium skill, SBUF — State Buffer, Who interferes with whom, states such a rule: GpSimd and VectorE share one port pair as an exclusive lock, whoever starts first has it for its whole instruction, and VectorE needs it for two SBUF inputs and for its 2-port modes. The trace agrees, with 0.87 to 1.21 us for an operation of 0.16 to 0.19 that came second, and with 2.74 us for the GpSimd pass that came second to `w_lo(2)`; whether CAST and TENSOR_SCALAR ran in such a mode, no trace shows. The prediction had named the two-input half of that rule and said that by it `w_lo(2)` and `w_lo(3)` would be held, but `w_lo(2)` started first and took its usual 2.29, and `w_lo(3)` came behind the passes, at 112.46; the gates' small operations fall under it as well, and they are many and depend on each other. The clock term was read from the `BG` product alone (4.39 us) without asking what is late next; VectorE was, 13 us further on. In a usual execution the clock does not fall there at all (e0), so there was nothing to win.

With these measured values put in afterwards, the sum is 7.0 - 2.7 + 1.8 - 3.1 = 3.0 us, and from the 452.8 of a usual execution 449.8; it fits because it was fitted, e0 and e7 giving three of its four terms.

## What to carry to other kernels

- Before work goes to GpSimd, look at what VectorE does in those us. Beside 512-column passes of VectorE the eight GpSimd passes cost 0.7 us of the pair (e3 against e7); beside a chain of tiny dependent operations each of these can last about as long as a GpSimd pass, and a chain of them is usually what another engine waits for.
- A sum worked out against one profiled execution holds for that execution. If its own time is well off the median, find out which stretches were long (the granted clock by windows), or profile again, before the gain is carried over.
- Where a stall or a slow stretch is to go, name the next engine in line: here 1.3 of 1.6 us were taken back behind the `BG` gap, by waits for VectorE and for a turn of rows among others, and VectorE took about one us behind g2.

## What the runs showed of the hardware that was not expected

- GpSimd's 128x512 subtractions (8 in 10.62 us; 1.14 to 1.22 each, and 2.74 for the first, beside a VectorE pass that began ahead of it) held VectorE operations on 4 to 32 columns for 0.87 to 1.21 us in place of 0.16 to 0.19. A held operation ends within 0.1 us behind the end of a pass, whatever its own size. With the passes 8 us later, two 512-column passes took 0.99 and 1.04 in place of 0.68, most others their usual time.
- The same kernel's clock was at 0.50 for different lengths in different executions: the first convolution took 5.60 or 4.67 us in the kernel before, 6.2 or 4.5 to 4.7 in the changed kernel and its variants.
- After a fill of 2.5 us of products and 2.8 us of nothing, the clock was still 1.00 when g2 started and fell at about 85.6, after 1.2 us of matmuls, in the middle of full work (e4). With a fill up to g2 it did not fall (e9).
